# Outputs scaled by ScalarE and added by Pool instead of in one VectorE operation, with the next image's casts behind them

## The diff under test

VectorE keeps the reciprocal and the factor. ScalarE reads the output from PSUM with the factor as its scale into `y_part`, two buffers of 128x256 f32 that lie over `qk_h`, and Pool adds `y_part` to y. TensorE waits for the bank by the new semaphore b_part. The outputs and additions are placed among the other work of `first` on ScalarE and Pool; ScalarE's normalisation of the next image is cut in two chunks around the last outputs, and VectorE's casts of it (`norm_high`) go from behind maximum 6 to the end of `first`.

```diff
--- before.py
+++ after.py
@@ -110,6 +110,8 @@
         b_nh, b_nl = sb("b_nh", [P, CT, TOKENS], F16), sb("b_nl", [P, CT, TOKENS], F16)
         b_xT = sb("b_xT", [P, CT, TOKENS])
         qk_h = sb("qk_h", [P, TOKENS], F16)
+
+        y_part = qk_h[:].bitcast(F32).rearrange("p (u n) -> p u n", u=2)
         qk_hl = sb("qk_hl", [P, TOKENS], F16)
         q_stack = sb("q_stack", [P, TOKENS], F16)
         k_stack = sb("k_stack", [P, TOKENS], F16)
@@ -199,6 +201,7 @@
         b_pv = sem("b_pv")
         b_yinv = sem("b_yinv")
         b_yfac = sem("b_yfac")
+        b_part = sem("b_part")
         b_y = sem("b_y")
         b_out = [sem(f"b_out{j}") for j in range(4)]
 
@@ -517,7 +520,7 @@
                         pe.wait_ge(n_["a"]["ve"], nth(b, 1, 3))
 
                     if j < 2:
-                        after(pe, b_y, nth(b, 8, j - 1))
+                        after(pe, b_part, nth(b, 8, j - 1))
                     else:
                         pe.wait_ge(b_vl, nth(b, 4, j - 1))
                     for t in range(2):
@@ -561,12 +564,12 @@
                     pe.wait_ge(b_el, nth(b, 8, jts[-1] + 1))
 
                     if it >= 6:
-                        pe.wait_ge(b_y, nth(b, 8, it - 5))
+                        pe.wait_ge(b_part, nth(b, 8, it - 5))
                 elif jts[0] == 0:
                     pe.wait_ge(b_el, nth(b, 8, 8))
 
                     if it >= 2:
-                        pe.wait_ge(b_y, nth(b, 8, it - 1))
+                        pe.wait_ge(b_part, nth(b, 8, it - 1))
                     else:
                         pe.wait_ge(b_vl, nth(b, 4, 4))
                 rows = slice(it * P, (it + 1) * P)
@@ -715,6 +718,8 @@
             def b_qk_high(b):
                 for c in range(CHUNKS):
                     act.wait_ge(b_qk, nth(b, 2, c + 1))
+
+                    after(act, b_y, nth(b, 8, -8))
                     nc.scalar.activation(qk_h[:, c * CHUNK:(c + 1) * CHUNK], pb[:, c, :], ACT.Copy).then_inc(b_qkh, 1)
 
             def b_v_high(b, js):
@@ -737,11 +742,27 @@
                     nc.scalar.activation(e_h[:, jt, :], src, ACT.Exp, scale=f_energy[:, 0:1])
                 nc.scalar.activation(e32[:, jt % 2, :], src, ACT.Exp, scale=f_energy[:, 0:1]).then_inc(b_exp, 1)
 
+            def b_scaled(b, it):
+                act.wait_ge(b_yfac, nth(b, 8, it + 1))
+
+                if it >= 2:
+                    act.wait_ge(b_y, nth(b, 8, it - 1))
+                elif not last_image(b):
+                    act.wait_ge(b_qkl, nth(b, 2, 4))
+                nc.scalar.activation(y_part[:, it % 2, :], result_bank(b, it)[:, 0:CH], ACT.Copy, scale=y_fac[:, it:it + 1]).then_inc(b_part, 1)
+
             def first(i, b, o, m, f):
                 if m: a_exponential(i + 1, 1)
+                for it in range(3):
+                    if o: b_scaled(i - 1, it)
                 if f: copy_T("a", i + 2, range(4))
-                if f: normalise("a", i + 2)
+                for it in range(3, 6):
+                    if o: b_scaled(i - 1, it)
+                if f: normalise("a", i + 2, (0,))
+                if o: b_scaled(i - 1, 6)
                 if m: a_out_high(i + 1)
+                if o: b_scaled(i - 1, 7)
+                if f: normalise("a", i + 2, (1,))
 
             def second(i, b, o, m, f):
                 if b: b_v_high(i, (0,))
@@ -910,44 +931,40 @@
                     dve.wait_ge(b_eh, nth(b, len(DVE_HIGH), DVE_HIGH.index(jt) + 1))
                 nc.vector.tensor_tensor(e_l[:, jt, :], e32[:, jt % 2, :], e_h[:, jt, :], ALU.subtract).then_inc(b_el, 1)
 
-            def b_result(b, it):
-
-                dve.wait_ge(b_copy, nth(b, 4, it // 2 + 1))
+            def b_factor(b, it):
+
                 dve.wait_ge(b_pv, nth(b, 8, it + 1))
                 nc.vector.reciprocal(y_inv[:, it:it + 1], result_bank(b, it)[:, CH:CH + 1]).then_inc(b_yinv, 1)
                 dve.wait_ge(b_yinv, nth(b, 8, it + 1))
                 nc.vector.tensor_tensor(y_fac[:, it:it + 1], y_inv[:, it:it + 1], f_out[:, 0:1], ALU.mult).then_inc(b_yfac, 1)
-                dve.wait_ge(b_yfac, nth(b, 8, it + 1))
-                nc.vector.scalar_tensor_tensor(y[:, it, :], result_bank(b, it)[:, 0:CH], y_fac[:, it:it + 1], y[:, it, :],
-                                               ALU.mult, ALU.add).then_inc(b_y, 1)
 
             def first(i, b, o, m, f):
                 if m: a_row_sum(i + 1, 0)
                 if m: a_maximum(i + 1, 1)
-                if o: b_result(i - 1, 0)
+                if o: b_factor(i - 1, 0)
                 if m: a_transpose(i + 1, 0)
                 if b: b_maximum(i, 0)
                 if m: a_row_sum(i + 1, 1)
-                if o: b_result(i - 1, 1)
+                if o: b_factor(i - 1, 1)
                 if b: b_maximum(i, 1)
                 if m: a_transpose(i + 1, 1)
                 if b: b_maximum(i, 2)
-                if o: b_result(i - 1, 2)
+                if o: b_factor(i - 1, 2)
                 if b: b_maximum(i, 3)
-                if o: b_result(i - 1, 3)
+                if o: b_factor(i - 1, 3)
                 if f: stats("a", i + 2)
                 if b: b_maximum(i, 4)
                 if f: group_mean("a", i + 2)
-                if o: b_result(i - 1, 4)
+                if o: b_factor(i - 1, 4)
                 if b: b_maximum(i, 5)
                 if f: group_scale("a", i + 2)
-                if o: b_result(i - 1, 5)
+                if o: b_factor(i - 1, 5)
                 if b: b_maximum(i, 6)
-                if f: norm_high("a", i + 2)
-                if o: b_result(i - 1, 6)
+                if o: b_factor(i - 1, 6)
                 if b: b_maximum(i, 7)
                 if b: b_max_split(i)
-                if o: b_result(i - 1, 7)
+                if o: b_factor(i - 1, 7)
+                if f: norm_high("a", i + 2)
 
             def second(i, b, o, m, f):
                 if m: a_out_low(i + 1, 0)
@@ -1060,11 +1077,24 @@
                 pool.nop(nofuse=True)
                 nc.gpsimd.tensor_copy(y[:, 2 * j:2 * j + 2, :], x1[:, 2 * j:2 * j + 2, :]).then_inc(b_copy, 1)
 
+            def b_add(b, it):
+                pool.wait_ge(b_copy, nth(b, 4, it // 2 + 1))
+                pool.nop(nofuse=True)
+                pool.wait_ge(b_part, nth(b, 8, it + 1))
+                pool.nop(nofuse=True)
+                nc.gpsimd.tensor_tensor(y[:, it, :], y_part[:, it % 2, :], y[:, it, :], ALU.add).then_inc(b_y, 1)
+
             def first(i, b, o, m, f):
                 if m: a_probabilities(i + 1, 0)
+                if o: b_add(i - 1, 0)
                 if m: a_probabilities(i + 1, 1)
+                for it in range(1, 5):
+                    if o: b_add(i - 1, it)
                 if b: b_keep(i, 0)
+                if o: b_add(i - 1, 5)
                 if f: rstd("a", i + 2)
+                for it in (6, 7):
+                    if o: b_add(i - 1, it)
                 if f: norm_low("a", i + 2)
                 for j in (1, 2):
                     if b: b_keep(i, j)
```

## The computation

```python
def _L0_conv_ref(x, w_qkv, w_proj, b_proj):      # layer a: 8 heads, windows of 32 tokens
    qkv = jnp.einsum('bnwc,cd->bnwd', x, w_qkv)
    ...
    attn = jax.nn.softmax(jnp.einsum('bhnqd,bhnkd->bhnqk', q, k) * scale, axis=-1)
    out = jnp.einsum('bhnqk,bhnkd->bhnqd', attn, v)
    ...
    return jnp.einsum('bnwc,cd->bnwd', out, w_proj) + b_proj

def _L1_conv_ref(x, Wq, Wk, Wv, gamma):          # layer b: 1 head, d = 32, all 1024 tokens
    ...
    energy = jnp.einsum('bid,bjd->bij', k, q)
    attn = jax.nn.softmax(energy, axis=-1)
    out = jnp.einsum('bij,bjc->bic', attn, v)
    ...
    return gamma * out

x = x + _L0_conv_ref(_gn(x), L0_conv_w_qkv, L0_conv_w_proj, L0_conv_b_proj)
x = x + _L1_conv_ref(_gn(x), L1_conv_Wq, L1_conv_Wk, L1_conv_Wv, L1_conv_gamma)
```

## Baseline

| | |
|---|---|
| time, median of 3 runs | 740.21 us (739.8 to 742.75) |
| profiled execution | 739.61 us, span 737.8 us, mean granted clock 0.938 |
| TensorE busy | 601.7 us (82%) |
| VectorE busy | 517.4 us (70%) |
| ScalarE busy | 298.4 us (40%) |
| Pool busy | 193.5 us (26%) |
| row maxima on VectorE, 128x1024 | 77.3 us, 64 of 1207 ns |
| ScalarE copy v_h<-pb, 128x512 | 18.8 us, 32 of 595 ns |
| ScalarE exponential e<-pb, 128x1024 | 71.3 us, 64 of 1114 ns |
| Pool a_nl<-a_xT,a_nh, 128x512 | 39.9 us, 32 of 1272 ns |
| Pool copy y<-x, 128x512 | 24.6 us, 32 of 781 ns |

### Its profile

The page is one execution under the profiler, slowest core; times in us unless marked ns, Lnnn a source line. Parts: engine busy times, 40 slices in busy tenths (PEclk is TensorE's granted clock), DMA queues, the critical chain, the costliest instruction groups (busy, mean ns, idle before and its releaser), DMA issues.

```text
span 737.8 us, 14831 instructions
## 1 busy us (share of the span) xinstructions
PE 601.7 (82%) x5859; PEld 433.7 (59%) x5859; DVE 517.4 (70%) x829; ACT 298.4 (40%) x390; POOL 193.5 (26%) x162
## 2 busy tenths in 40 slices
PE   2565694599798988899898988899888989667987
PEld 2255372457575666657674767666665757444756
DVE  4745367777858878687868877786868785854664
ACT  2323242276125741385225631485226631541071
POOL 4512152303304241305203241305212241002000
PEclk9695896899999999999999999999999999978999
DMA  4032315031421224031502323031502212201001
GB/s 149 15 101 58 85 31 136 2 85 31 122 59 40 67 54 136 16 101 30 145 32 57 71 73 90 14 100 28 151 30 70 61 44 80 69 3 36 29 16 58
DMA packets 40306, 47.51 MB, mean 64 GB/s; under 512 B 6848, under 2 KB 32320, under 8 KB 40256
## 3 DMA queue, kind: packets, MB, share of 16 engines
q1 hardware_dynamic: 36960, 43.47, 22.3%
q10 hardware_dynamic: 3296, 3.34, 1.4%
HBM read 10.09 MB, written 8.39 MB: 25 GB/s over the span
## 4 chain that ended last, share of the span: by engine, by line
PE 54%; DVE 22%; issue 8%; ACT 6%; POOL 5%; SPq 3%; DMA 2%; DVEq 0%; ACTq 0%; POOLq 0%
PE pb L250 7%; PE pb L251 6%; PE pb L252 6%; PE pa L250 6%; PE pa L251 6%; PE pa L252 6%; PE pa L484 4%; PE pb L554 3%; POOL b_nl L1042 3%; DVE a_nh L833 3%; PE pb L536 3%; DVE ast L800 3%; SPq L318 2%; DVE max_neg L896 2%; DVE a_rsum L855 2%
## 5 line engine op out<-in xcount | busy, mean ns | idle before, releaser
L250 PE MATMUL pb<-v_h,e_h 128*128 128x257 f16 x464 | 127.4, 275 | 0.0
L252 PE MATMUL pb<-v_h,e_l 128*128 128x257 f16 x464 | 126.4, 272 | 0.0
L251 PE MATMUL pb<-v_l,e_h 128*128 128x257 f16 x464 | 126.0, 272 | 0.0
L896 DVE TENSOR_REDUCE max_neg<-pb 128x1 f32<-128x1024 f32 x64 | 77.3, 1207 | 65.3 <-PE pb L536 65.3
L911 DVE TENSOR_TENSOR e_l<-e,e_h 128x1024 f16<-128x1024 f32 x64 | 77.8, 1223 | 17.1 <-ACT e L738 15.5
L738 ACT ACTIVATE e<-pb,f_energy 128x1024 f32<-128x1024 f32 x64 | 71.3, 1114 | 14.8 <-PE pb L554 14.8
L1049 POOL TENSOR_TENSOR xb<-xin,bias 128x2048 f32<-128x2048 f32 x8 | 36.3, 4537 | 126.6 <-DVE x L876 126.6
L536 PE MATMUL pb<-q_stack,k_stack 96*128 96x512 f16 x128 | 40.4, 399 | 30.7 <-DMA k_stack<-qk_hl 16.3
L686 ACT ACTIVATE a_xT<-a_xT,anb,ar 128x512 f32<-128x512 f32 x32 | 23.4, 802 | 96.9 <-POOL anb L1033 96.9
L250 PE MATMUL pa<-a_nh,wqkv_h 128*128 128x512 f16 x128 | 50.5, 394 | 11.6 <-DVE before_turn L867 6.0
L1054 POOL TENSOR_TENSOR before_turn<-before_turn,a_rinv 128x1024 f32<-128x1024 f32 x16 | 30.6, 1913 | 89.9 <-DVE a_rinv L857 89.9
(11 more groups left out here) (135 smaller groups left out, 1395.6 us busy)
## 6 DMA issues: line engine op xcount, KB each, us to landing
xin<-in_x SPq DMA_DIRECT2D x16, 512.0 KB, 4.6
diag<-qkT SPq DMA_DIRECT2D x64, 128.0 KB, 2.3
diag<-turned SPq DMA_DIRECT2D x64, 128.0 KB, 2.4
turned<-before_turn SPq DMA_DIRECT2D x128, 64.0 KB, 2.0
out<-y SPq DMA_DIRECT2D x24, 256.0 KB, 2.1
out<-y ACTq DMA_DIRECT2D x8, 256.0 KB, 2.1
q_stack<-qk_hl SPq DMA_DIRECT2D x8, 128.0 KB, 2.3
k_stack<-qk_hl SPq DMA_DIRECT2D x8, 128.0 KB, 2.4
```

The lines of the kernel that those rows point to most:

```text
L250: nc.tensor.matmul(out_ap, lh, rh, start=start, stop=False)
L251: nc.tensor.matmul(out_ap, lh, rl, start=False, stop=False)
L252: return nc.tensor.matmul(out_ap, ll, rh, start=False, stop=stop)
L896: nc.vector.tensor_reduce(max_neg[:, it:it + 1], pb[:, 0:2, :].rearrange("p a n -> p (a n)"), X, ALU.max, negate=True).then_inc(b_max, 1)
```

## Forecast, written ahead of the run

VectorE and TensorE were taken to hold the step in turns. About 3 us in each of five full steps, plus 1 us in each of two steps without casts, less 1 us, took 740 to 724 us, 8 times in 10 between 713 and 735.

## Timing with the edit

New time over old: 0.9708, so faster.

The changed kernel takes 717.5 us (717.24 to 718.97) against 740.0 us: the ratio is 0.9708, with a 95% interval of 0.9687 to 0.9730. The prediction was 724 us, between 713 and 735.

The account below looks back on a forecast made before the run.

Parts of the forecast that it names:

- Pool's work beside VectorE: In each full step, the in-order relay and Pool's traffic beside VectorE might add 5 us, giving 750 us; slower: 0.07.
- The gap of 2.86 us: Mid-step, TensorE's idle 2.86 us, after its last output and until output y is added, goes.
- the slow matmuls: First twelve value matmuls after TensorE's idle time, about 2.6 us against 1.3 for the next twelve: about 1.3 us goes.
- the casts, taken out from ahead of output 6: Mid-step on VectorE, four casts of 3.34 us hold TensorE up; they move behind the last factor.
- What is given back: Mid-step, casts ahead of splits and the second normalisation half ahead of row maxima cost 2 us, leaving 2.1 us gained.
- The first third of a step: Three y operations on VectorE's path, 1.2 us, are removed; Pool's probabilities give back 0.4 of it.
- The give-back: In a step's first third, Pool's probabilities give back 0.4 us of the 1.2 us gained.
- The steps without casts: The two steps without casts gain 1 us each.
- The last image's longer relay: At the last image, outputs passing through three engines cost 1 us.
- The sum: Over the kernel, about 3 us a step times five full steps is 15 us; with the other terms, 16 us gained.

## Afterwards

### Why the prediction was right in direction and range, and what it had wrong

**The main cause.** The relay (outputs read by ScalarE and added by Pool) does two things in the stretch around the last two outputs of an image. It takes eight operations of 0.48 us a step from VectorE. And it puts Pool's additions of outputs 6 and 7 ahead of Pool's subtractions of the next image, which therefore start only behind VectorE's last factor and no longer beside its small operations and most of its casts. The second was not in the prediction, which names Pool's work beside VectorE only as a way to a slower kernel, and alone it brings the larger part. The kernel before with nothing but a wait that holds Pool's subtractions back until output 7 took 723.3 us against 740 us. The relay with the casts at their old place took 716.2 us, and 733.9 us when Pool's subtractions were put ahead of its last two additions. The VectorE time itself is worth 6 to 7.6 us when Pool is away: with a dummy operation of the same length behind each factor the 716.2 us became 723.75. The other two parts of the change roughly cancel: with the relay in place, the casts' move behind the last factor brings 5 us (716.2 to 710.9), and cutting ScalarE's normalisation in two costs 6 (710.9 to 717.5).

**The gap of 2.86 us and the slow matmuls go.** The prediction said that TensorE's idle 2.86 us ahead of the first value projection goes, and with it 1.3 us of matmuls at the lower clock. Both do: the first value projection starts with no gap, and the twelve matmuls behind it take 1.4 us instead of 2.7 us, at a granted clock of 1.00 instead of 0.57 (the stretch before includes other work). But the 1.3 us is not worth 1.3 us to a step: in one of the five steps of the kernel before the clock stayed at 1.00 behind the same gap, and TensorE then waited 0.55 us more for VectorE; that step took 81.0 us and the others 81.8 to 82.0. In the four others the clock was at 1.2 GHz behind the gap and back at 2.4 GHz after twelve matmuls. This is in line with the Trainium skill, "TensorE: Matmul & The Clock Gate", Part 1, by which the throttled clock is the default state and activity releases it.

**Why they go.** Here the prediction was wrong. It said that the casts, taken out from ahead of output 6, free TensorE. That holds for the first value projection only: in the kernel before with the casts moved alone its gap went, but one of 2.48 us came back ahead of the third value projection, with a clock of 0.66 in the five microseconds around it, and the kernel took 738.7 us. And with the relay and the casts at their old place the gap was 0.18 us. The failing step took 3.34 us for the cost of four casts, wherever they stand. Alone they take 1.42 us; 3.34 us is their time beside Pool's subtractions, which in the kernel before ran from 305.02 to 309.98 beside casts from 304.53 to 307.87. The multiplication that makes the output's factor, 0.16 us, took 0.92 us there for the same reason; the prediction gave it no price of its own.

**What is given back.** I took 2 us a step for the casts and for the second half of the normalisation now lying ahead of other work; it was 1.5 us, from 2.86 + 1.3 us gained and 2.64 us kept. It stands in two gaps: TensorE waits 0.87 us for ScalarE's row maxima and 0.65 us for the values' low part. With the normalisation uncut the step took 76.8 us instead of 77.9 and the kernel 710.9 us, about 6 us less than the changed one, so most of it comes from cutting ScalarE's normalisation. It makes the casts wait for 0.84 us and delays the copies behind it.

**The first third of a step.** I took 0.8 us (1.2 for three outputs on the path, less 0.4 for Pool's probabilities); it was 1.25 us. VectorE's second transposition does wait for Pool's probabilities as forecast, 0.65 us instead of 0.16. But TensorE's next scores hang on the maximum ahead of that wait: at TensorE's transposes of the next image the lead has grown by 0.78 us, and output 3, whose 0.48 us no longer stand ahead of the statistics, adds the rest. The give-back was the term that was too large.

**The steps without casts and the last image.** I took 1 us of gain for each of two steps; the first brought about 0.8 us, the second lost 0.05 us. The last image's longer relay costs 1.0 us, as forecast.

**The sum.** 3.0 us a step were forecast and 3.89 measured in most steps (3.12 in the one where the clock of the kernel before did not fall), which is about 4 of the 6.5 us by which the time was under the forecast. The steps without casts and the last image took about 1 us back. The rest, 3.2 us in the trace, is a gain that the prediction had no term for. It falls in the step in which no outputs run yet: there TensorE waited 3.96 us for the split of the maxima, behind the casts, in the kernel before, and the clock was 0.72 from 148 to 154 us; in the changed kernel that wait is 0.42 us, waits of 0.44 and 1.92 us follow, and the clock stays at 1.00. The changed kernel is 0.4 us behind at the statistics of that step (129.95 against 129.55) and 3.2 us ahead at the first factor. The casts' move alone, without the relay, brings 2.9 us there. That the range held is in part luck: the part of the change in which the prediction saw most of its gain brought nothing by itself, and the order of Pool's work, which it did not weigh as a gain, brought the larger part.

The two parts of the cause do not simply add up, and the changed kernel has a thin margin: with 0.4 us more on VectorE behind each factor of the changed kernel the time is 739.85 us, as before, since the casts then meet Pool again, the short gap grows to 1.99 us and the clock falls.

### What to carry to other kernels

Before you price a row of VectorE, look at what Pool did in the same microseconds: compare an instruction's shortest and median times (the casts before: 412 and 832 ns), and if they differ, first try to hold Pool's work until VectorE's urgent stretch is over, which needs one wait. An instruction put ahead of others on an in-order engine also delays them, and that can be its real effect, good or bad. Holding it too short does not help: with Pool held only until the casts were done the kernel took 736.6 us, and until the last output 723.3 us. And test the parts of a change alone and in company: here the casts' move that the gain seemed to come from was worth nothing by itself and 5 us with the relay, and a third part, the cut of the normalisation, cost about 6 us.

### What the runs showed of the hardware

VectorE's cast of 128x512 from f32 to f16 in SBUF takes 0.41 to 0.43 us alone. In the kernel before, where only the first of each four runs ahead of Pool's subtractions of 1.24 us each, the median is 0.83 us and the longest takes 1.39 us. Small VectorE operations suffer as much: y_fac of 128x1, with two inputs in SBUF, takes 0.16 us alone and up to 1.14 us beside Pool, and the low part of max_hl, 128x8, 0.17 and 1.07 us. The reciprocal of 128x1, which reads PSUM, stays at 0.10 to 0.17 us in the middle steps of every run, and the row maxima from PSUM at 1.17 to 1.23 us. Pool loses less: its four subtractions take 4.96 us beside the casts and 4.51 us when held until the last output. The Trainium skill, "SBUF — State Buffer", section "SBUF: two separate sides", says that VectorE and GpSimd share one pair of ports as an exclusive lock: VectorE's operations in a two-port mode or with two inputs in SBUF want it, whoever starts first keeps it for its whole instruction, and the other is fully blocked. These rows agree: the operations that grow are of those kinds, and the extra on a tiny one, at most 1.0 us, stays below one of Pool's subtractions. That the ports are the reason, no run here shows by itself.

The length of one gap of TensorE does not by itself tell what the clock does behind it. In the kernel before, four of the five gaps of 2.86 to 2.88 us ahead of the first value projection were followed by a granted clock of 0.58 to 0.61 over 4 us, and the fifth by 1.00. It fell behind three of five gaps of 2.85 to 2.87 us with Pool's subtractions ahead of its last additions, and behind two of five of 2.48 us with the casts moved alone. It fell behind all five of 1.99 us in the changed kernel with the dummy operations, and not behind one of 1.92 us in the changed kernel nor one of 2.03 us with the casts moved alone. The changed kernel's gaps of 0.87 and 0.65 us one behind the other, and gaps of 0.20 us, were never followed by a fall. A step in which the clock stayed up was shorter by 0.8 us in the kernel before and by 0.8 to 1.0 us with Pool's subtractions ahead of its last additions.
